# A key quarter moved into the end of the attention before, and a query load that waits for a store

## The edit

Three edits belong together. TensorE makes the first key quarter of the next batch's first piece before the last values of an attention, not after its last sums; it waits there for the exponential that frees the bank. ScalarE copies that quarter's high half and splits the next batch's second context piece between its copies of the values and of the sums. VectorE takes the low half and the low part of the split ahead of the first reciprocals, and the four reciprocals are spread over the quarters differently. Apart from this, SyncE holds back the second batch's queries of groups 1 to 3 until the rotated rows have been stored.

```diff
--- before.py
+++ after.py
@@ -834,6 +834,8 @@
                 sp.wait_ge(scores_done, b * PAIRS_B)
                 sp.wait_ge(down.stored, (max(TURN[b], down.AHEAD) + 1) * 32)
                 sp.dma_start(q[:, :, 0].bitcast(F32), scr["q"][b, :, :, 0]).then_inc(q_in[0], 16)
+                if TURN[b] < down.AHEAD:
+                    sp.wait_ge(chain.xs_stored, b * 16)
                 sp.dma_start(q[:, :, 1:].bitcast(F32), scr["q"][b, :, :, 1:]).then_inc(q_in[1], 16)
 
             def store(b, c):
@@ -956,11 +958,11 @@
                 at_least(act, v_done, (b - 1) * TT + old // NP * TT + END[old % NP])
                 proj.split_hi(nc, act, b, p)
 
-            def keys_hi(b, p):
+            def keys_hi(b, p, chunks=range(HC)):
                 w, t0 = WIDTH[p], FROM[p] * P
-                for c in range(HC):
+                for c in chunks:
                     act.wait_ge(k_done, (b * NP + p) * HC + c + 1)
-                    if c == 1 and p < NP - 1 and (p != 1 if b else p):
+                    if c == 1 and p < NP - 1 and (p > 1 if b else p):
                         context_hi(b, p + 1)
                     nc.scalar.activation(kt[:, 0, c, t0:t0 + w], kv[c][:, 0:w], ACT.Identity,
                                          bias=bk[:, c:c + 1]).then_inc(k_hi, 1)
@@ -1035,6 +1037,9 @@
                     if c and n % 2 == 0 and t == 4:
                         collect_sums(b, c - 1)
                 collect_values(b, HC - 1)
+                if b + 1 < B:
+                    keys_hi(b + 1, 0, (0,))
+                    context_hi(b + 1, 1)
                 collect_sums(b, HC - 1)
 
             def first_piece():
@@ -1076,7 +1081,7 @@
                     if b == 1:
                         down.split_hi(nc, act, down.AHEAD)
                     chain.butterfly_hi(nc, act, room, b - 1)
-                keys_hi(b, p)
+                keys_hi(b, p, range(0 if p else 1, HC))
                 if p == 1:
                     context_hi(b, 2)
                 if p == 5:
@@ -1114,16 +1119,16 @@
 
         @block.vector
         def _(dve):
-            def keys_lo(b, p):
+            def keys_lo(b, p, chunks=range(HC)):
                 w, t0 = WIDTH[p], FROM[p] * P
-                for c in range(HC):
-                    if c == 1 and p < NP - 1 and (p != 1 if b else p):
+                for c in chunks:
+                    if c == 1 and p < NP - 1 and (p > 1 if b else p):
                         proj.split_lo(nc, dve, b, p + 1)
                     dve.wait_ge(k_hi, (b * NP + p) * HC + c + 1)
                     nc.vector.scalar_tensor_tensor(kt[:, 1, c, t0:t0 + w], kv[c][:, 0:w], bk[:, c:c + 1],
                                                    kt[:, 0, c, t0:t0 + w].bitcast(F32), ALU.add, ALU.subtract).then_inc(k_lo, 1)
-                    if b and p == 0 and c < 2:
-                        chain.last_recips(nc, dve, b - 1, 2 + c)
+                    if b and p == 0 and c:
+                        chain.last_recips(nc, dve, b - 1, c)
 
             def add(b, c, j, z):
                 g = b * HC + c
@@ -1211,10 +1216,11 @@
             def later_piece(b, p):
 
                 if p == 0:
+                    keys_lo(b, 0, (0,))
+                    proj.split_lo(nc, dve, b, 1)
                     dve.wait_ge(tot_out, b * HC)
                     dve.wait_ge(acc_out, b * HC)
-                    for k in range(2):
-                        chain.last_recips(nc, dve, b - 1, k)
+                    chain.last_recips(nc, dve, b - 1, 0)
                 if p == 2:
                     chain.first_moments(nc, dve, room, b - 1)
                 if p == 3:
@@ -1227,7 +1233,7 @@
                     if b == 1:
                         down.split_lo(nc, dve, down.AHEAD)
                     chain.butterfly_lo(nc, dve, room, b - 1)
-                keys_lo(b, p)
+                keys_lo(b, p, range(0 if p else 1, HC))
                 if p == 0:
                     butterflies(b, 0, HC)
                 if p == 1:
@@ -1269,7 +1275,7 @@
 
         @block.tensor
         def _(pe):
-            def keys(b, p):
+            def keys(b, p, chunks=range(HC)):
                 n, w = b * NP + p, WIDTH[p]
                 if n == 0:
                     for chunk in range(HC):
@@ -1398,7 +1404,7 @@
                 for p in range(NP):
                     if b or p:
                         pe.wait_ge(c_lo, pieces_split(b * NP + p + 1))
-                    keys(b, p)
+                    keys(b, p, range(1 if b and p == 0 else 0, HC))
                     if b == 0 and p == 0:
                         pe.wait_ge(qu.w_lo, 2 * HC)
                     if b == 0 and 1 <= p <= B:
@@ -1427,6 +1433,10 @@
                     if i == 1:
                         pe.wait_ge(v_out, (b + 1) * TT)
                     weigh(b, i - 1)
+                if b + 1 < B:
+                    pe.wait_ge(exp_done, (b + 1) * PAIRS_B - 2)
+                    pe.wait_ge(c_lo, pieces_split((b + 1) * NP + 1))
+                    keys(b + 1, 0, (0,))
                 weigh(b, STEPS - 1)
                 for n in range(3):
                     owed(b, HC - 1, n)
```

## The program it belongs to

```python
B, S, H, T, NH, HD = 4, 512, 512, 1601, 16, 32
h = layernorm(x)                              # (4, 512, 512)
q, k, v = h @ Wq.T + bq, ctx @ Wk.T + bk, ctx @ Wv.T + bv      # heads of 32
p = softmax(where(mask, clip(q @ k.T / sqrt(HD), -50, 50), -50))
delta = rs * ((p @ v) @ Wo.T + bo)
x = x + layernorm(delta) * gamma + beta
y = fwht(layernorm(x) * SU_ug) / 64
y = silu(y @ Wgate.T * s_gate) * (y @ Wup.T * s_up)
x = x + (fwht(y * SU_dp) / 64) @ Wdown.T * s_down
```

## Baseline

| what | value |
|---|---|
| median of 3 runs | 1423.67 us (1423.61 to 1425.2) |
| the profiled execution: its time / its span | 1422.6 us / 1420.8 us |
| TensorE busy | 1407.3 us, 99% |
| VectorE busy | 1108.6 us, 78% |
| ScalarE busy | 813.8 us, 57% |
| granted TensorE clock, mean | 0.999 |
| store of the rotated rows (`scr_xs<-cx_xs`), three issues of 2048 KB | median 7.8 us from issue to landing |
| load of queries, groups 1 to 3 (`cx_q<-scr_q`), three issues of 1536 KB | median 10.5 us from issue to landing |

### One profiled run, no edit

How to read it: one execution, slowest core, us unless ns; L and a number is a source line. 1 busy time by engine, 2 the same in 40 slices (tenths; PEclk the granted TensorE clock), 3 DMA queues, 4 the chain that set the end, 5 groups by cost and what they waited for, 6 DMA issues and landing times. The chain is left out here.

```text
span 1420.8 us, 25127 instructions
## 1 busy us (share of the span) xinstructions
PE 1407.3 (99%) x10354; PEld 954.4 (67%) x10354; DVE 1108.6 (78%) x1659; ACT 813.8 (57%) x1021; POOL 90.1 (6%) x129
## 2 busy tenths in 40 slices
PE   9999999999999999999999999999999999999999
PEld 7886333787333688333689433587788888888887
DVE  7686999885999896899886899888865665655655
ACT  5337999346899535899635899624433333323331
POOL 2000000100000110000100000110000010100100
PEclk9999999999999999999999999999999999999999
DMA  8554000636000425100414600264245554455544
GB/s 271 149 197 163 10 10 10 193 113 243 13 10 10 150 92 187 44 12 10 147 62 167 268 17 10 68 267 156 97 163 202 187 182 149 148 202 185 199 155 178
DMA packets 55041, 180.91 MB, mean 127 GB/s; under 512 B 11296, under 2 KB 25888, under 8 KB 42768
## 3 DMA queue, kind: packets, MB, share of 16 engines
q1 hardware_dynamic: 39808, 116.08, 22.8%
q0 software_dynamic: 15120, 63.23, 13.2%
HBM read 111.97 MB, written 67.31 MB: 126 GB/s over the span
## 5 line engine op out<-in xcount | busy, mean ns | idle before, releaser
L1026 ACT ACTIVATE cx_probs<-cx_sc,proj_mbias 128x1024 f32<-128x1024 f32 (+1 forms) x416 | 442.4, 1113 | 41.3 <-PE cx_sc L1313 32.6
L1172 DVE TENSOR_SCALAR cx_probs<-cx_probs 128x1024 f32<-128x1024 f32 (+1 forms) x416 | 270.0, 684 | 36.1 <-ACT cx_probs L1026 34.1
L1138 DVE TENSOR_TENSOR cx_padd<-cx_probs,cx_probs 128x1024 f32<-128x1024 f32 x192 | 233.7, 1217 | 4.7 <-DMA scr_xs<-cx_xs 3.5
L1313 PEld LDWEIGHTS cx_sc<-cx_q,cx_kt 32*128 32x128 f32 (+1 forms) x2496 | 102.2, 180 | 183.7 <-ACT cx_probs L1026 167.4
L1342 PE MATMUL cx_acc<-cx_probs,cx_vt 128*32 128x512 f32 (+1 forms) x1664 | 218.0, 596 | 3.8 <-DVE cx_probs L1172 3.8
L1313 PE MATMUL cx_sc<-cx_q,cx_kt 32*128 32x512 f32 (+1 forms) x2496 | 203.0, 425 | 4.3 <-ACT cx_probs L1026 4.0
L140 PE MATMUL ff_yp<-hand_wds,ff_held 128*128 128x512 f32 x624 | 143.7, 390 | 0.1
L140 PEld LDWEIGHTS ff_yp<-hand_wds,ff_held 128*128 128x128 f32 x624 | 117.1, 188 | 24.8 <-DVE ff_kept L1889 0.5
L1822 DVE TENSOR_TENSOR ff_x<-ff_yp,ff_x 128x512 f32<-128x512 f32 x120 | 80.6, 688 | 57.1 <-PE ff_yp L140 57.1
L1354 PE MATMUL cx_tot<-cx_padd,cx_ones 128*32 128x256 f32 x1536 | 121.0, 391 | 0.0
L965 ACT ACTIVATE cx_kt<-cx_sc,proj_bk 128x256 fp32r<-128x256 f32 (+1 forms) x96 | 44.2, 478 | 71.6 <-PE cx_sc L140 71.1
(11 more groups left out here) (304 smaller groups left out, 2081.4 us busy)
## 6 DMA issues: line engine op xcount, KB each, us to landing
ff_x<-scr_x SPq DMA_DIRECT2D x30, 1024.0 KB, 4.9
scr_x<-ff_x SPq DMA_DIRECT2D x28, 1024.0 KB, 4.0
proj_raw<-in_ctxT SPq DMA_DIRECT2D x20, 512.0 KB, 5.7
hand_wds<-scr_wd POOLq DMA_DIRECT2D x7, 1024.0 KB, 9.9
scr_q<-cx_q SPq DMA_DIRECT2D x3, 2048.0 KB, 6.3
cx_wo<-scr_wo POOLq DMA_DIRECT2D x3, 2048.0 KB, 12.9
scr_xs<-cx_xs POOLq DMA_DIRECT2D x3, 2048.0 KB, 7.8
cx_q<-scr_q SPq DMA_DIRECT2D x3, 1536.0 KB, 10.5
```

Of the source, the lines that this page charges most:

```text
L1026: nc.scalar.activation(prob(N)[0:r], bank_of(n)[0:r], ACT.Exp, bias=mbias[0:r, b, t:t + 1], scale=SCALE).then_inc(exp_done, 1)
L1138: nc.vector.tensor_tensor(padd[z][(g * QP + j) % 2][:], prob(2 * i + z)[:], prob(2 * i + 2 + z)[:], ALU.add).then_inc(added[z], 1)
L1172: nc.vector.tensor_scalar(prob(N)[0:r], prob(N)[0:r], LOW, HIGH, ALU.max, ALU.min).then_inc(clip_done, 1)
L1313: last = nc.tensor.matmul(bank_of(2 * i + h // 2)[0:r, h % 2], kt[own, z, c, t * P:t * P + r], q[own, y, c], start=n == 0, stop=n == 2)
```

## Timing with the edit

New time over old: 1.0042, so close to no change.

| | before | after |
|---|---|---|
| median | 1423.64 us (10 runs, 1421.77 to 1425.2) | 1429.69 us (10 runs, 1426.61 to 1432.58) |
| ratio | | 1.0042, 95% interval 1.0031 to 1.0053 |
| profiled execution, time / span | 1422.6 / 1420.8 us | 1431.37 / 1429.6 us |
| granted TensorE clock, mean | 0.999 | 0.996 |

A forecast was written before the change was run, and what follows sets the result against it. TensorE, busy for 99% of the span, was taken to bound the kernel, so filling its idle time counts. 1423.7 - 2.8 (gap) - 3.0 (held queries) = 1417.9 us; predicted 1418.0 us, range 1416.2 to 1420.3.

The forecast's parts named there:

- the gap at the attention's end: Before an attention's last values: the next batch's key quarter fills TensorE's 0.94 us gap at three of four ends, 2.8 us.
- the held queries: Start of second batch's attention: with 1.5 MB of queries held, the rotated rows' store lands near 352 to 353, gaining 3.0 us.
- The step that failed: After the attention: ScalarE copies sums about 0.5 us later, but the output projection comes over 20 us later; costs nothing.
- The other side: Later sums copy and spread reciprocals delay heads; TensorE waits at output projection three times for 3 us: 1427 us; slower 0.03.

## Review

### Why the prediction was wrong

**The main cause.** The change made the kernel 6.05 us slower (1423.64 to 1429.69 us) because the context split of the next batch's second piece, moved some 3 us forward, frees the buffer of the raw context, and so starts the 512 KB load of the third piece together with the loads of the reciprocals that normalise the previous batch's heads. The longest of those loads took 11.0, 12.6 and 11.9 us in the three batches in place of 9.7, 8.6 and 8.4. VectorE, which has the key copies behind the normalisation, came late, and TensorE waited 1.75, 3.44 and 2.68 us at the second piece's values, where it had not waited, and then ran 24 matmuls in up to 7.37 us in place of 5.63. Two runs show it from both sides: with the 512 KB load alone held until the heads had landed, the changed kernel took 1419.66 us, and with the context split alone moved in the kernel before, that one took 1428.67 us beside 1423.37.

**Right: the gap at the attention's end.** The forecast was that a key quarter fills 0.94 us at three of four ends, 2.8 us. TensorE's wait for the last clips fell from 3.8 us in four to 0.9 us in one. By the starts of the same matmuls the gain was a little less, 0.5, 0.8 and 1.1 us.

**Right: the held queries.** The forecast was 3.0 us from a store of the rotated rows that lands in time once 1.5 MB of queries wait for it. The store took 6.8 us instead of 12.4, TensorE's wait of 1.97 us fell to 0.22, and the stretch from the first output projection to the scores behind the first sums took 83.35 us in place of 86.73. With only this part taken back it took 86.93 us. The forecast counted the queries alone, but a 512 KB load of context behind them on SyncE's queue is held as well (345.02 before, 355.67 after); how much of the store's 5.6 us comes from each was not tested.

**The step that failed** is the one on what the copies moved at the batch's start would cost: it said that the sums' copy comes about 0.5 us later, that the output projection comes over 20 us later, "so this costs nothing". The delay was right (in the third batch's traces the sums' copy starts 1.5 us later, and 0.9 of that the changed kernel was late before), but the price of nothing was 7.9 us of waits and 5.1 us of slow matmuls in the profiled execution. It was wrong twice. First, it counted the moved operations by their own time and did not ask which transfer the context split sets free: the split is what the SyncE queue waits for (484.24 us before, 481.43 after, while the heads' loads went from 479.69 to 481.23). Second, it took the output projection as the first consumer of the heads. VectorE meets them earlier: in its program the normalisation stands ahead of the second piece's key copies, which TensorE waits for some 16 us after the heads' loads are issued. In the third batch of the kernel before that had about 2 us to spare: the last reciprocals landed near 489.7 (481.1 + 8.6), and 4.2 us after the normalisation begins TensorE can go on (495.29 to 499.50 after), so 491.6 would have done for its start at 495.80. The landing of 495.2 (482.6 + 12.6) is 3.6 us past that, and TensorE waited 3.44. The same sum leaves 2.1 us to spare in the fourth batch and only 0.8 in the second (landing at 257.8 + 9.7 = 267.5, TensorE's start at 272.54).

**The sum put right:** 1423.6 - 2.8 - 3.0 + 7.9 (the three waits) + 5.1 (three times 24 matmuls in 7.37, 7.37 and 7.21 us in place of 5.63) = 1430.8 us, beside 1431.37 of the profiled execution and a median of 1429.69. Without the slow matmuls it is 1425.7. The clock's part shows in the ten executions: three with a mean granted clock of 0.999 took 1426.61, 1427.03 and 1428.97 us, four with 0.995 or 0.996 took 1430.97 to 1432.58. For the kernel with the load held, 1423.4 - 2.8 - 3.0 + 1.8 = 1419.4; measured 1419.66.

**The other side had been named:** late heads that make TensorE wait three times for 3 us, with 1427 us. The size was near, the place was not: TensorE waited at the second piece's values, before the output projection that the forecast had named. The chance of 0.03 for a slower kernel was far too low, because the slack of the reciprocals' loads had not been read from the rows. The cause given for it, the later copy of the sums and the spread reciprocals, was not the main one: with the load held these stay as they are and the waits are 1.8 us in sum. That remainder would fit the heads' loads being issued 3.4 us instead of 4.9 ahead of the first piece's values; it was not isolated by a run of its own.

**Beside it, the Trainium skill,** page "DMA: Bandwidth & Descriptors", section "Queues, rings and completion order", says that each DMA engine takes turns between the queues that have work for it, packet by packet. The traces fit that, though none of their rows shows the turns: a load on SyncE's queue takes time from loads that GpSimd's queue issues at the same time, 12.3 us for the longest in place of 8.6 where only the split was moved. How much each transfer took from the others stays open: with the 512 KB held back until the heads had landed the longest was 9.2, 10.0 and 9.9 us in the three batches, beside 9.7, 8.6 and 8.4 in the kernel before, and why it is longer in two of them was not found.

### What to carry to other kernels

Before moving an operation, list what waits for it, transfers included: an operation that ends the use of a buffer starts the next load, and here the longest of the loads beside it landed 1.8 to 2.6 us later than with that load held (11.0, 12.6 and 11.9 us against 9.2, 10.0 and 9.9). Find the transfer with the least slack in the stretch (landing time against the first instruction that is stuck behind it in program order, not the one that reads it) and keep other loads away from it; here one wait on the issuing queue was worth 10.0 us. The same rule, used on purpose, gave the 3.4 us of the held query load. A wait on a queue also holds whatever stands behind it there, so list that too.

### What the hardware showed that was not expected

The length of a wait did not settle whether TensorE came back at the lower clock. After 1.97 us (the kernel before) and 1.75 us (after) it did, with 0.66 granted over 359 to 364 us and 0.51 over 276 to 279 us. After 2.14 us (the changed kernel without the held queries) and 2.29 us (the context split alone) the granted clock stayed at 1.00, and the 24 matmuls behind the 2.14 us took 5.74 us. These are the same two waits of the program: 1.75 and 2.14 us stand before the second batch's second piece of values, 1.97, 2.04 and 2.29 us follow the store of the rotated rows. Windows (busy us and instruction count of PE, PEld, DVE, ACT and POOL, then the granted clock, the DMA engines' busy share and GB/s) behind the waits of 1.97, 2.14 and 2.29 us:

```profile
359.00:364.00 5.00, 5.00 (x44) 1.92 (x48) 5.00 (x7) 3.75 (x4) 0.00 (x0) 0.66 0.01 2
276.00:280.00 4.00, 4.00 (x20) 3.29 (x19) 4.00 (x6) 0.92 (x2) 0.00 (x0) 1.00 0.60 247
362.00:366.00 4.00, 3.79 (x48) 1.20 (x40) 4.00 (x6) 3.57 (x4) 0.00 (x0) 1.00 0.01 2
```

After 2.04, 2.40, 2.68, 3.27 and 3.44 us it fell each time. A fall cost up to 1.7 us for 24 matmuls, as much as a short wait itself. It adds to the spread, which was 6.0 us over 10 runs of the changed kernel and 1.4 us over 5 with the load held: the changed kernel's executions with a mean granted clock of 0.999 took at most 1428.97 us, those with 0.996 or less at least 1430.97. The Trainium skill, page "TensorE: Matmul & The Clock Gate", section "Part 1: The HAM clock gate (the "warmup" mystery)", says of a kernel's start that the number of slow matmuls differs between runs of one kernel. The granted clocks here, 0.995 to 0.999 over the runs of one kernel, fit that for waits in its middle; matmuls were not counted run by run.
